# Adding five partial adjacency blocks with accumulating DMAs in HBM in place of additions on VectorE in SBUF

## The chip, the cores and the metric

The kernel runs on one core of a Trainium2 chip. The metric is the time of one launch on the device, in microseconds (us). TensorE (PE) does the matmuls, VectorE (DVE) and ScalarE (ACT) the elementwise work; GpSimd (POOL) issues the indirect and the accumulating DMAs, and SyncE (SP) issues most plain DMAs. Each engine runs its own instructions in program order; engines meet only at semaphores.

## The reference

A graph of 6250 nodes with 128 features and 106250 edges (`src`, `dst`, sorted by `dst`, one loop per node) goes through four residual blocks. Every block normalizes the rows, applies a ReLU, runs a graph network, and adds its result to `x`:

```python
h = maximum(layernorm(x), 0);  x = x + L0(h)   # edge weights from a small MLP, one convolution
h = maximum(layernorm(x), 0);  x = x + L1(h)   # two GCN convolutions, 128 -> 256 -> 128
h = maximum(layernorm(x), 0);  x = x + L2(h)   # message MLP, segment sum, update MLP
h = maximum(layernorm(x), 0);  x = x + L3(h)   # three GCN convolutions
# each convolution sums rows over the edges:
out = segment_sum(norm[:, None] * xt[src], dst, num_segments=6250)
```

After L0 the sums over the edges have no weight of their own beyond a factor per node. Six of them follow, and all six use the same matrix: for each pair of nodes, how many edges join them.

## The kernel before

**Matrix.** The nodes make `DB` = 49 blocks ("windows") of 128. The adjacency matrix lies in HBM as `adj`, fp16, one block of 128 x 6272 counts for each window w, seen as `adj_rows[w]`. Behind the 49 window blocks lie five *spare* blocks, `adj_rows[SPARE + n]`. The edges are put in by 832 indirect DMAs of GpSimd that add single counts (`scatter`, L581, in 208 groups of four); the sorted edges are cut into runs of 1024, and those edges of a run that belong to the window in which the run before it ended go to a row of a spare block instead. Which spare block is set by `SETS` = (0, 28), (28, 38), (38, 44), (44, 47), (47, 49): spare n holds such rows for the windows of set n.

**Layers.** `LAYERS` = 6 sums over the edges, q = 0 to 5. `UNITS` is the order of the work: in layer 0, each set's spare block and then its windows (54 units: 0 is spare 0, 1 to 28 are windows 0 to 27, 29 is spare 1, 30 to 39 are windows 28 to 37, 40 is spare 2, 41 to 46 windows 38 to 43, 47 is spare 3, 48 to 50 windows 44 to 46, 51 is spare 4, 52 and 53 windows 47 and 48); in layers 1 to 5 one spare block, in which all five are summed, and then the 49 windows.

**A unit on PE.** `add_sources` (L832 on) does 49 matmuls of a 128 x 128 piece of the block with 384 columns (three bf16 parts of the node table), L850 in the profile, or L842 where the block comes from `spare_sum`. A window ends with one more matmul, `add_spare` (L858), that adds what the spare unit gave. Between the thirds of a unit lies the dense work of the window before it (L870, L881, L890, L893). DVE then reduces the three parts (L1266) and makes the next table.

**Blocks on their way in.** SP loads each block in two halves, of 25 and 24 pieces, into a ring `halves` of `AR` = 5 slots. Half n goes to slot n % 5, and waits until half n - 5 has been used (`half_used`, which PE counts up after each half). In layer 0 the load of the first half of spare n also waits for as many scatters as the set n needs (`needed`; the last set waits for all). The loads are one list in the order of n, so whatever stops one stops all that follow.

**The sum of the spare blocks.** In layer 0 the halves of each spare block, once in the ring, are also copied or added into `spare_sum` in SBUF by DVE (`combine`, called by `take_spare`, L1292 and L1295). The semaphore `combined` counts these ten operations, and the load that takes over the slot of such a half waits for its operation. In layers 1 to 5 the spare unit's matmuls read `spare_sum`; nothing is loaded for it. Before layer 0 the same memory holds scratch of the stages ahead (`chunk`, `chunk_t`, `table_f`, `dst_rest`, `src_mlp`).

**GpSimd's program** is, in order: constants, 880 gathers of rows (`gather`), 832 `scatter` instructions, and nothing after them.

Of the kernel before, what the change touches and what calls it, by code (L numbers as in the profile page):

```python
# [4 lines left out]
P = 128  # L5
N = 6250
E = 106250
D = 128
MH = 64
# [5 lines left out]
CB = 5  # L15
NC = -(-NW // CB)
NB = NC * CB
CN = CB * P
# [13 lines left out]
KPAD = TPAD  # L32
# [8 lines left out]
DB = -(-N // P)  # L41

SETS = ((0, 28), (28, 38), (38, 44), (44, 47), (47, DB))
EARLIER = len(SETS) - 1
SPARE = DB
# [10 lines left out]
HALVES = ((0, 25), (25, DB))  # L56
HALF_C = 25
AR = 5
# [4 lines left out]
UNITS = [(0, w) for n, (w0, w1) in enumerate(SETS) for w in [SPARE + n, *range(w0, w1)]]  # L63
# [7 lines left out]
def after(eng, sem, value):  # L71

    if value > 0:
        eng.wait_ge(sem, value)
# [24 lines left out]
def build(nc, a, out):  # L99
# [12 lines left out]
    with ExitStack() as ctx, ExitStack() as early:  # L112
        def sb(name, shape, dt=f32, at=ctx):
            return at.enter_context(nc.sbuf_tensor(name, shape, dt))

        def sem(name):
            return ctx.enter_context(nc.semaphore(name))
# [8 lines left out]
        dinv = sb("dinv", [P, 2, NB])  # L126
        deg_ok = sb("deg_ok", [P, 2, NB])
        ident = sb("ident", [P, P])
        stats = sb("stats", [P, CB, nc.vector.BN_STATS_DIM])
        moments = sb("moments", [P, CB, nc.vector.BN_AGGR_DIM])  # L130
        rstd = sb("rstd", [P, CB])


        spare_sum = sb("spare_sum", [P, DB, P], f16)
        room = spare_sum[:, :, :].rearrange("p c j -> p (c j)").bitcast(f32)
        chunk = room[:, 0:CN].rearrange("p (b d) -> p b d", b=CB)
        chunk_t = room[:, CN:2 * CN]
        table_f = room[:, 2 * CN:3 * CN].rearrange("p (b d) -> p b d", b=CB)
        dst_rest, src_mlp = (room[:, 2 * CN + k * CB * MH:2 * CN + (k + 1) * CB * MH].rearrange("p (b m) -> p b m", b=CB)
                             for k in range(2))  # L140
# [39 lines left out]
        window_iota_b = sb("window_iota_b", [P, P], bf16, early)  # L180
        ident_b = sb("ident_b", [P, P], bf16, early)
        ones = sb("ones", [P, P], f32, early)
        in_sets = sb("in_sets", [P, EARLIER, TC], f32, early)
        in_sets_p = sb("in_sets_p", [P, EARLIER], f32, early)
        last_window_i = sb("last_window_i", [P, TC], i32, early)
        last_window = sb("last_window", [P, TC], f32, early)
        last_step = sb("last_step", [P, TC], f32, early)
# [3 lines left out]
        weight_parts = sb("weight_parts", [P, 2, S, PARTS + 1], bf16, early)  # L191
        logit = sb("logit", [P, 2, S], f32, early)
        tanh_half = sb("tanh_half", [P, 2, S], f32, early)


        with ExitStack() as first:
            step_iota = sb("step_iota", [P, KPAD], f32, first)
            window_f = sb("window_f", [P, KPAD], f32, first)
            shift = sb("shift", [P, P], f32, first)
            upto = sb("upto", [P, P], bf16, first)  # L200
# [7 lines left out]
        place_n = step_iota.ap().bitcast(i32)  # L208
# [24 lines left out]
        halves = sb("halves", [P, AR, HALF_C, P], f16)  # L233
# [92 lines left out]
        degree_roots = sem("degree_roots")  # L326

        in_sets_set = sem("in_sets_set")
        combined = sem("combined")
        spared = sem("spared")  # L330
        needed_counted = sem("needed_counted")
        needed_set = sem("needed_set")
        rows_n_set = sem("rows_n_set")
# [80 lines left out]
                skip_runtime_bounds_check_because="a step's window is at most the last one, as the merge path has it")[1]  # L414


        def half_number(u, half):
            q, w = UNITS[u]
            return 2 * (u if q == 0 else FIRST[1] + (q - 1) * DB + w) + half

        SPARE_HALVES = {half_number(UNITS.index((0, SPARE + n)), half): 2 * n + half for n in range(len(SETS)) for half in range(2)}


        def spares(u):
# [11 lines left out]
        def _(sp):  # L436
# [50 lines left out]
            for g in range(GROUPS):  # L487
# [5 lines left out]


            sp.wait_ge(added, GROUPS * S)
            halves_in = sorted((half_number(u, half), u, half) for u in range(len(UNITS)) for half in range(2)
                               if UNITS[u][0] == 0 or UNITS[u][1] < SPARE)
            for n, u, half in halves_in:
                q, w = UNITS[u]
                if (q, w, half) == (0, SPARE + EARLIER, 0):  # L500
                    for s in range(S):
                        sp.wait_ge(scattered[s], 16 * SCATTERS)
                elif q == 0 and w >= SPARE and half == 0:
                    sp.wait_ge(needed_set, 1)
                    at_least = sp.value_load(needed[0:1, w - SPARE:w - SPARE + 1], min_val=16 * RUN_TILES, max_val=16 * SCATTERS)
                    for s in range(S):
                        sp.wait_ge(scattered[s], at_least)
                c0, c1 = HALVES[half]
                after(sp, half_used, n - AR + 1)
                if n - AR in SPARE_HALVES:  # L510
                    sp.wait_ge(combined, SPARE_HALVES[n - AR] + 1)
                sp.dma_start(halves[:, n % AR, 0:c1 - c0, :].rearrange("p c j -> p (c j)"),
                             adj_rows[w, :, c0 * P:c1 * P]).then_inc(half_in[n % AR], 16)
                if q == LAYERS - 1 and half == 1 and 5 <= w < DB:
                    b = w - 5
                    sp.wait_ge(out_set, b + 1)
                    sp.dma_start(out[b * P:(b + 1) * P, :], x[:, b, :]).then_inc(out_stored, 16)
# [10 lines left out]
        def _(pool):  # L528
# [58 lines left out]
            pool.wait_ge(zeroed, 16 * (BLOCKS + 1))  # L587
            for g in range(SCATTERS):
                scatter(g)

        @block.scalar
        def _(act):
# [115 lines left out]
        def _(pe):  # L708
# [123 lines left out]
            def add_sources(u, c0, c1):  # L832
                q, w = UNITS[u]
                for c in range(c0, c1):
                    if c == 0:
                        after(pe, reduced, u - 2)
                    if q > 0 and w == SPARE:
                        if c == 0:
                            pe.wait_ge(combined, 2 * len(SETS))
                        if c == DB - 2:  # L840
                            pe.wait_ge(tabled, q * DB - 1)
                        last = nc.tensor.matmul(ps_sum[u % 3], spare_sum[:, c, :], parts[q % 2][:, c, :, :].rearrange("p t d -> p (t d)"),  # L842
                                                start=(c == 0), stop=(c == DB - 1))
                        if c == DB - 1:
                            last.then_inc(spared, 1)
                        continue
                    n = half_number(u, int(c >= HALF_C))
                    if c in (0, HALF_C):
                        pe.wait_ge(half_in[n % AR], 16 * (n // AR + 1))
                    last = nc.tensor.matmul(ps_sum[u % 3], halves[:, n % AR, c - HALF_C * (c >= HALF_C), :],  # L850
                                            parts[q % 2][:, c, :, :].rearrange("p t d -> p (t d)"),
                                            start=(c == 0), stop=(w >= SPARE and c == DB - 1))
                    if c in (HALF_C - 1, DB - 1):
                        last.then_inc(half_used, 1)
# [72 lines left out]
        def _(dve):  # L927
# [345 lines left out]
                nc.vector.tensor_tensor(to[:, 2, :], left_d[:, :], to[:, 1, :], ALU.subtract).then_inc(signal, 1)  # L1273

            def take_spare(u):
                q, w = UNITS[u]
                if q > 0:
                    dve.wait_ge(spared, q)
                else:
                    dve.wait_ge(half_used, half_number(u, 1) + 1)  # L1280
                reduce_sum(u, summed_f[:, :])
                split(summed_f[:, :], spare_parts, spare_set)
                if q == 0:
                    combine(w - SPARE, u)


            def combine(k, u):
                for half, (c0, c1) in enumerate(HALVES):
# [87 lines left out]
```

## Time and profile before

| | |
|---|---|
| time, three runs | 5155.33, 5156.97 and 5157.49 us; median 5156.97 us |
| time of the profiled execution | 5155.33 us |
| its span in the trace | 5153.6 us (1.7 us lie around it) |
| granted TensorE clock, mean | 0.771 |
| PE busy | 3960.7 us (77%) |
| DVE busy | 2755.2 us (53%) |
| POOL busy | 2182.5 us (42%) |
| scatters (L581) | 832, first start 1326.5 us, last start 2907.7 us |
| first matmul of layer 0 | 2322.67 us |
| first matmul of layer 1 | 2942.92 us |

All times inside the execution are microseconds from the start of the span. Layer 0 runs beside the last part of the scatters; layers 1 to 5 come after them.

### The profile page before, as it was taken

The numbers are of one execution on the slowest core, as the hardware profiler recorded it, in microseconds if no ns is written. First come the engines' busy times: TensorE is split into PE (matmuls) and PEld (weight loads), VectorE is DVE, ScalarE is ACT, GpSimd is POOL, SyncE is SP. The second block draws the span as 40 slices with busy tenths as digits, with TensorE's granted clock in tenths as the row PEclk, the third lists the DMA queues.
The fourth block names the chain that finished last, engine by engine and source line by source line (L and its number), as shares of the span: only waits on it lengthen the run. The fifth ranks groups of instructions, "written<-read, shape, count | busy, mean of one in ns | idle before, by whom it ended". The sixth has DMA issues, their size and how long they took to land.

```text
span 5153.6 us, 78618 instructions
## 1 busy us (share of the span) xinstructions
PE 3960.7 (77%) x24714; PEld 2757.8 (54%) x24714; DVE 2755.2 (53%) x12286; ACT 1064.1 (21%) x3150; POOL 2182.5 (42%) x1746
## 2 busy tenths in 40 slices
PE   3355555555566666529983799999999999999999
PEld 3333434433455555426652466666666666666666
DVE  4688888888888888772221244444443333332111
ACT  0122222222566666500100011111110000000000
POOL 1277777777888888888888400000000000000000
PEclk7555555555555555559996899999999999999999
DMA  2388888888655555426754455555555665665665
GB/s 69 114 256 264 256 257 266 258 258 263 144 107 108 106 108 106 71 32 164 168 138 88 131 177 176 177 161 169 165 167 175 188 193 177 193 189 181 197 200 166
DMA packets 498090, 873.95 MB, mean 170 GB/s; under 512 B 168940, under 2 KB 343612, under 8 KB 490780
## 3 DMA queue, kind: packets, MB, share of 16 engines
q1 hardware_dynamic: 330652, 779.40, 48.1%
q0 software_dynamic: 162496, 87.75, 11.7%
q8 instruction: 216, 3.54, 0.3%
q10 hardware_dynamic: 4544, 1.77, 0.2%
q14 instruction: 182, 1.49, 0.1%
HBM read 714.37 MB, written 154.34 MB: 169 GB/s over the span
## 4 chain that ended last, share of the span: by engine, by line
PE 45%; POOL 32%; issue 12%; DMA 8%; DVE 2%; SPq 0%; POOLq 0%; ACT 0%; DVEq 0%; ACTq 0%
PE ps L850 38%; POOL adj L581 19%; POOL rows L573 14%; DMA adj<-count,place 5%; DMA rows<-table,src_of 2%; PE ps L881 1%; DMA h_rows<-rows 1%; PE ps L890 1%; PE ps L858 1%; PE ps L842 1%; PE ps L893 1%; PE ps L870 0%; PE ps L763 0%; PE ps L718 0%; DVE spare_sum L1058 0%
## 5 line engine op out<-in xcount | busy, mean ns | idle before, releaser
L850 PE MATMUL ps<-parts,halves 128*128 128x384 bf16 x14651 | 2495.6, 327 | 144.1 <-DMA halves<-adj 126.1
L850 PEld LDWEIGHTS ps<-parts,halves 128*128 128x128 f16 x14651 | 1436.0, 98 | 1036.1 <-issue 133.6
L581 POOL DMA_INDIRECT adj<-count,place x832 | 1315.1, 1581 | 268.0 <-issue 230.5
L573 POOL DMA_INDIRECT rows<-table,src_of x880 | 842.4, 957 | 402.5 <-issue 256.8
L1266 DVE TENSOR_REDUCE summed_f<-ps 128x128 f32<-128x384 f32 x255 | 142.2, 558 | 1393.8 <-PE ps L858 1369.2
L782 PE MATMUL ps<-dst_mlp,onehot_t 128*128 x2640 | 367.0, 232 | 154.6 <-DVE pre L1134 99.2
L813 PE MATMUL ps<-rows,onehot 128*128 128x128 f32 x1760 | 438.0, 430 | 2.1 <-ACT onehot L658 2.1
L813 PEld LDWEIGHTS ps<-rows,onehot 128*128 128x128 f32 x1760 | 399.7, 332 | 3.5 <-ACT onehot L658 3.5
L782 PEld LDWEIGHTS ps<-dst_mlp,onehot_t 128*128 128x128 bf16 x2640 | 274.9, 104 | 236.8 <-issue 176.7
L682 ACT COPY source_t<-ps 128x128 f32<-128x128 f32 x196 | 52.2, 266 | 1665.5 <-PE ps L870 1665.5
L796 PE MATMUL ps<-weight_parts,onehot_b 128*128 128x4 bf16 x880 | 131.5, 184 | 320.7 <-DVE weight_parts L1157 318.1
L804 PE MATMUL ps<-inv_parts,low_t 128*128 128x147 bf16 x880 | 147.5, 322 | 282.4 <-DVE low_t L1185 282.4
L658 ACT ACTIVATE onehot<-distance,norm 128x128 f32<-128x128 f32 x880 | 281.0, 390 | 251.9 <-DVE norm L1199 251.9
L1206 DVE TENSOR_TENSOR acc<-acc,ps 128x128 f32 x880 | 252.7, 287 | 102.6 <-DVE acc L1206 3.2
L796 PEld LDWEIGHTS ps<-weight_parts,onehot_b 128*128 128x128 bf16 x880 | 91.7, 104 | 399.6 <-issue 377.6
L650 ACT ACTIVATE distance<-window_iota,local_dst 128x128 f32<-128x128 f32 x880 | 281.0, 390 | 9.3 <-DVE inv_parts L1178 2.2
L804 PEld LDWEIGHTS ps<-inv_parts,low_t 128*128 128x128 bf16 x880 | 83.0, 129 | 345.5 <-DVE low_t L1185 333.8
L1193 DVE SCALAR_TENSOR_TENSOR inv_all<-chunk_iota,chunk_of,ps 128x147 f32<-128x147 f32 x880 | 267.0, 356 | 0.7 <-PE ps L804 0.6
L1107 DVE SCALAR_TENSOR_TENSOR same<-key_row,key,first_weight 128x128 bf16<-128x128 f32 x832 | 243.0, 348 | 10.8 <-DMA key_row<-key_list 10.1
L625 ACT COPY onehot_t<-ps 128x512 bf16<-128x512 bf16 x220 | 128.9, 586 | 412.9 <-PE ps L773 404.9
L1125 DVE TENSOR_SCALAR onehot_b<-window_iota_b,local_dst 128x128 bf16<-128x128 bf16 x880 | 169.2, 276 | 0.0
L756 PE MATMUL ps<-ident,spare_sum 128*128 128x128 f32 x100 | 26.5, 431 | 185.3 <-DVE spare_sum L1226 109.3
(225 smaller groups left out, 3593.9 us busy)
## 6 DMA issues: line engine op xcount, KB each, us to landing
halves<-adj SPq DMA_DIRECT2D x299, 800.0 KB, 4.4
halves<-adj SPq DMA_DIRECT2D x299, 768.0 KB, 4.3
adj<-slot_of SPq DMA_DIRECT2D x54, 1568.0 KB
h_rows<-rows SPq DMA_DIRECT2D x220, 256.0 KB, 3.3
rows<-h_rows SPq DMA_DIRECT2D x220, 256.0 KB, 3.8
key_row<-key_list SPq DMA_DIRECT2D x208, 256.0 KB
low_row<-low_list SPq DMA_DIRECT2D x220, 128.0 KB, 3.4
rows<-table,src_of POOLq DMA_INDIRECT x880
```

The source lines that it names most:

```text
L573: nc.gpsimd.indirect_dma_start(out=rows_0[:, g % RING, s, :], out_offset=None, in_=table[:, :], in_offset=bass.IndirectOffsetOnAxis(ap=src ...
L581: nc.gpsimd.indirect_dma_start(out=adj[:, :], out_offset=bass.IndirectOffsetOnAxis(ap=place[:, k:k + 1], axis=0), in_=count16[:, k:k + 1], ...
L650: last = nc.scalar.activation(distance[:, g % 2, s, :], window_iota[:, :], ACT.Abs, bias=local_dst[:, k:k + 1], scale=-1.0)
L658: last = nc.scalar.activation(onehot[:, g % SUMS, s, :], distance[:, g % 2, s, :], ACT.Relu, bias=norm[:, g % NORMS, s:s + 1], scale=-4.0)
L782: last = nc.tensor.matmul(ps_mlp[:, g % 2, s, :], onehot_t[:, g % 2, s, :], dst_mlp[:, bass.ds(window[s], 1), part, :].rearrange("p o m -> ...
L796: last = nc.tensor.matmul(ps_deg[:, bass.ds(window[s] * (PARTS + 1), PARTS + 1)], onehot_b[:, g % HELD, s, :], weight_parts[:, g % 2, s, : ...
L804: last = nc.tensor.matmul(ps_inv[:, g % 2, s // 2, s % 2, :, :].rearrange("p t c -> p (t c)"), low_t[:, g % 2, s, :], inv_parts[:, :, :].r ...
L813: last = nc.tensor.matmul(products[:, g % SUMS, s, :], onehot[:, g % SUMS, s, :], rows[:, g % RING, s, :], start=True, stop=True)
L850: last = nc.tensor.matmul(ps_sum[u % 3], halves[:, n % AR, c - HALF_C * (c >= HALF_C), :], parts[q % 2][:, c, :, :].rearrange("p t d -> p ...
L1107: last = nc.vector.scalar_tensor_tensor(same[:, s, :], key_row[:, n % KEYS, s, :], key[:, n * S + s:n * S + s + 1], first_weight[:, :], AL ...
L1193: last = nc.vector.scalar_tensor_tensor(inv_all[:, s, :, :], chunk_iota[:, :, :], chunk_of[:, k:k + 1], ps_inv[:, j, s // 2, s % 2, :, :], ...
L1206: nc.vector.tensor_tensor(to, to, products[:, g % SUMS, s, :], ALU.add).then_inc(added, 1)
```

## The change

The spare blocks are summed in HBM. SP loads the halves of the five spare blocks in layer 0 as before. GpSimd, when it has issued its scatters, issues eight DMAs that add the halves of spare 1 to 4, from their slots of the ring, into spare 0 in HBM; for each half, the one of spare k + 1 waits for that of spare k. A load that takes over the slot of such a half waits for its accumulating DMA. In layers 1 to 5 the spare block is loaded from HBM into the ring like any other; its halves and those of window 0 come in turns (spare half 0, window half 0, spare half 1, window half 1), since PE does the last piece of the spare unit in the midst of window 0's. `spare_sum` and DVE's `combine` are gone, and the scratch that shared memory with it, with some constants, has buffers of its own.

```diff
-        spare_sum = sb("spare_sum", [P, DB, P], f16)
-        room = spare_sum[:, :, :].rearrange("p c j -> p (c j)").bitcast(f32)
-        chunk = room[:, 0:CN].rearrange("p (b d) -> p b d", b=CB)
-        chunk_t = room[:, CN:2 * CN]
...
+        chunk = sb("chunk", [P, CB, D])
+        chunk_t = sb("chunk_t", [P, CN])
...
-        combined = sem("combined")
-        spared = sem("spared")
+        combined = [[sem(f"combined{n}_{half}") for half in range(2)] for n in range(EARLIER)]
...
         def half_number(u, half):
             q, w = UNITS[u]
-            return 2 * (u if q == 0 else FIRST[1] + (q - 1) * DB + w) + half
-
-        SPARE_HALVES = {half_number(UNITS.index((0, SPARE + n)), half): 2 * n + half for n in range(len(SETS)) for half in range(2)}
+            k = u - FIRST[q]
+            return 2 * FIRST[q] + 2 * half + k if q > 0 and k < 2 else 2 * u + half
+
+        SPARE_HALVES = {half_number(UNITS.index((0, SPARE + n)), half): (n - 1, half) for n in range(1, len(SETS)) for half in range(2)}
...
-            halves_in = sorted((half_number(u, half), u, half) for u in range(len(UNITS)) for half in range(2)
-                               if UNITS[u][0] == 0 or UNITS[u][1] < SPARE)
+            halves_in = sorted((half_number(u, half), u, half) for u in range(len(UNITS)) for half in range(2))
...
                 after(sp, half_used, n - AR + 1)
+                if (q, w) == (1, SPARE):
+                    sp.wait_ge(combined[EARLIER - 1][half], 16)
                 if n - AR in SPARE_HALVES:
-                    sp.wait_ge(combined, SPARE_HALVES[n - AR] + 1)
+                    k, its = SPARE_HALVES[n - AR]
+                    sp.wait_ge(combined[k][its], 16)
...
             for g in range(SCATTERS):
                 scatter(g)
 
+            pool.wait_ge(half_used, 2)
+            for n, (k, half) in SPARE_HALVES.items():
+                c0, c1 = HALVES[half]
+                pool.wait_ge(half_in[n % AR], 16 * (n // AR + 1))
+                if k > 0:
+                    pool.wait_ge(combined[k - 1][half], 16)
+                nc.gpsimd.dma_start(adj_rows[SPARE, :, c0 * P:c1 * P],
+                                    halves[:, n % AR, 0:c1 - c0, :].rearrange("p c j -> p (c j)"),
+                                    accum_op=ALU.add, max_dma_last_dim=4096).then_inc(combined[k][half], 16)
...
-                    if q > 0 and w == SPARE:
-                        if c == 0:
-                            pe.wait_ge(combined, 2 * len(SETS))
-                        if c == DB - 2:
-                            pe.wait_ge(tabled, q * DB - 1)
-                        last = nc.tensor.matmul(ps_sum[u % 3], spare_sum[:, c, :], parts[q % 2][:, c, :, :].rearrange("p t d -> p (t d)"),
-                                                start=(c == 0), stop=(c == DB - 1))
+                    if q > 0 and w == SPARE and c == DB - 2:
+                        pe.wait_ge(tabled, q * DB - 1)
                     last = nc.tensor.matmul(ps_sum[u % 3], halves[:, n % AR, c - HALF_C * (c >= HALF_C), :],
...
-                if q > 0:
-                    dve.wait_ge(spared, q)
-                else:
-                    dve.wait_ge(half_used, half_number(u, 1) + 1)
+                dve.wait_ge(half_used, half_number(u, 1) + 1)
                 reduce_sum(u, summed_f[:, :])
                 split(summed_f[:, :], spare_parts, spare_set)
-                if q == 0:
-                    combine(w - SPARE, u)
-
-            def combine(k, u):
-                for half, (c0, c1) in enumerate(HALVES):
-                    n = half_number(u, half)
-                    dve.wait_ge(half_in[n % AR], 16 * (n // AR + 1))
-                    if k == 0:
-                        nc.vector.tensor_copy(spare_sum[:, c0:c1, :], halves[:, n % AR, 0:c1 - c0, :]).then_inc(combined, 1)
-                    else:
-                        dve.wait_ge(combined, 2 * k)
-                        nc.vector.tensor_tensor(spare_sum[:, c0:c1, :], spare_sum[:, c0:c1, :], halves[:, n % AR, 0:c1 - c0, :],
-                                                ALU.add).then_inc(combined, 1)
```

## Rows read from the trace of the kernel before

**Rows 1.** The page's chain that ended last: shares by engine, then by line.

```profile
PE 45%; POOL 32%; issue 12%; DMA 8%; DVE 2%; SPq 0%; POOLq 0%; ACT 0%; DVEq 0%; ACTq 0%
PE ps L850 38%; POOL adj L581 19%; POOL rows L573 14%; DMA adj<-count,place 5%; DMA rows<-table,src_of 2%; PE ps L881 1%; DMA h_rows<-rows 1%; PE ps L890 1%; PE ps L858 1%; PE ps L842 1%; PE ps L893 1%; PE ps L870 0%; PE ps L763 0%; PE ps L718 0%; DVE spare_sum L1058 0%
```

**Rows 2.** PE's waits, 2300 to 3000 us: total us, times, longest.

```profile
PE ps L850 <- DMA halves<-adj: 126.1, 4, 83.1
```

**Rows 3.** PE's timeline in layer 0: start us, us, what, [idle before <-releaser].

```profile
2587.36 0.33 PE L858 MATMUL ps<-spare_parts,slot_of 128*128 128x384 bf16 x1
2600.11 4.90 PE L850 MATMUL ps<-parts,halves 128*128 128x384 bf16 x17 [12.42 <-DMA halves<-adj]
...
2619.17 2.93 PE L850 MATMUL ps<-parts,halves 128*128 128x384 bf16 x17
2621.93 0.27 PE L870 MATMUL ps<-ident,source 128*128 128x128 f32 x1
2622.04 2.93 PE L850 MATMUL ps<-parts,halves 128*128 128x384 bf16 x17
...
2701.11 0.33 PE L858 MATMUL ps<-spare_parts,slot_of 128*128 128x384 bf16 x1
2784.58 4.83 PE L850 MATMUL ps<-parts,halves 128*128 128x384 bf16 x17 [83.14 <-DMA halves<-adj]
...
2795.44 8.13 PE L850 MATMUL ps<-parts,halves 128*128 128x384 bf16 x49
...
2849.02 0.33 PE L858 MATMUL ps<-spare_parts,slot_of 128*128 128x384 bf16 x1
2850.84 2.92 PE L850 MATMUL ps<-parts,halves 128*128 128x384 bf16 x17 [1.50 <-DMA halves<-adj]
...
2886.01 0.33 PE L858 MATMUL ps<-spare_parts,slot_of 128*128 128x384 bf16 x1
2915.32 4.32 PE L850 MATMUL ps<-parts,halves 128*128 128x384 bf16 x17 [28.98 <-DMA halves<-adj]
...
2925.67 8.13 PE L850 MATMUL ps<-parts,halves 128*128 128x384 bf16 x49
...
2942.92 2.93 PE L842 MATMUL ps<-parts,spare_sum 128*128 128x384 bf16 x17
```

**Rows 4.** GpSimd's timeline: the end of the scatters.

```profile
2907.74 1.56 POOL L581 DMA_INDIRECT adj<-count,place  x1 [0.30 <-issue]
```

**Rows 5.** Line L581, scatters, 2625 to 2912 us: ns min/median/max; idle us, times.

```profile
L581 POOL DMA_INDIRECT adj<-count,place x146: 1555/1561/2730, 2623.8 to 2907.7; - x146
  DMA adj<-count,place: 14.9, 13
```

**Rows 6.** L581 by stretch: POOL busy (instructions), PE clock, DMA share, GB/s.

```profile
2701.00:2784.00 83.00, 69.60 (x45) 0.53 0.25 11
2784.00:2886.00 102.00, 78.10 (x50) 0.98 0.63 165
```

**Rows 7.** DMA issues: KB each, median us from issue to landing.

```profile
halves<-adj SPq DMA_DIRECT2D x299, 800.0 KB, 4.4
h_rows<-rows SPq DMA_DIRECT2D x220, 256.0 KB, 3.3
```

**Rows 8.** The chain in order of time: the longest landing of a scatter on it.

```profile
2804.50 9.79 DMA adj<-count,place
```

**Rows 9.** Who touches the ring `halves` on DVE: ns min/median/max, first and last start.

```profile
L1295 DVE TENSOR_TENSOR spare_sum<-spare_sum,halves x8: 1751/1786/1821, 2614.8 to 2931.0; 128x3200 f16<-128x3200 f16 x4, 128x3072 f16<-128x3072 f16 x4
L1292 DVE COPY spare_sum<-halves x2: 942/974/1006, 2335.2 to 2336.1; 128x3200 f16<-128x3200 f16 x1, 128x3072 f16<-128x3072 f16 x1
```

**Rows 10.** Layers 1 to 5 by stretch: PE, PEld, DVE, ACT, POOL busy, PE clock, DMA share, GB/s.

```profile
2943.00:3330.00 387.00, 387.00 (x2501) 254.91 (x2500) 176.30 (x629) 45.37 (x164) 0.00 (x0) 1.00 0.56 174
3330.00:4800.00 1470.00, 1470.00 (x9393) 949.46 (x9392) 522.45 (x1788) 96.60 (x336) 0.00 (x0) 1.00 0.57 179
```

More of the change, by code:

```diff
@@ L131, in build @@
         rstd = sb("rstd", [P, CB])
-        spare_sum = sb("spare_sum", [P, DB, P], f16)
-        room = spare_sum[:, :, :].rearrange("p c j -> p (c j)").bitcast(f32)
-        chunk = room[:, 0:CN].rearrange("p (b d) -> p b d", b=CB)
-        chunk_t = room[:, CN:2 * CN]
-        table_f = room[:, 2 * CN:3 * CN].rearrange("p (b d) -> p b d", b=CB)
-        dst_rest, src_mlp = (room[:, 2 * CN + k * CB * MH:2 * CN + (k + 1) * CB * MH].rearrange("p (b m) -> p b m", b=CB)
-                             for k in range(2))
+        table_f = sb("table_f", [P, CB, D])
         w_mlp_cat = sb("w_mlp_cat", [P, 2 * MH])
@@ L182, in build @@
         ones = sb("ones", [P, P], f32, early)
+        shift = sb("shift", [P, P], f32, early)
         in_sets = sb("in_sets", [P, EARLIER, TC], f32, early)
         in_sets_p = sb("in_sets_p", [P, EARLIER], f32, early)
+        upto = sb("upto", [P, P], bf16, early)
         last_window_i = sb("last_window_i", [P, TC], i32, early)
@@ L193, in build @@
         tanh_half = sb("tanh_half", [P, 2, S], f32, early)
+        dst_rest = sb("dst_rest", [P, CB, MH], f32, early)
+        src_mlp = sb("src_mlp", [P, CB, MH], f32, early)
         with ExitStack() as first:
@@ L198, in build @@
             window_f = sb("window_f", [P, KPAD], f32, first)
-            shift = sb("shift", [P, P], f32, first)
-            upto = sb("upto", [P, P], bf16, first)
             rows_n = sb("rows_n", [P, 2, TC, P], f32, first)
@@ L207, in build @@
             spare_row = sb("spare_row", [P, SLOTS, RUN_TILES], f32, first)
-        place_n = step_iota.ap().bitcast(i32)
+            place_n = sb("place_n", [P, KPAD], i32, first)
         src_i, dst_i = (rows_n[:, e, :, :].rearrange("p c j -> p (c j)").bitcast(i32) for e in range(2))
@@ L834, in add_sources @@
                 for c in range(c0, c1):
-                    if c == 0:
-                        after(pe, reduced, u - 2)
-                    if q > 0 and w == SPARE:
-                        if c == 0:
-                            pe.wait_ge(combined, 2 * len(SETS))
-                        if c == DB - 2:
-                            pe.wait_ge(tabled, q * DB - 1)
-                        last = nc.tensor.matmul(ps_sum[u % 3], spare_sum[:, c, :], parts[q % 2][:, c, :, :].rearrange("p t d -> p (t d)"),
-                                                start=(c == 0), stop=(c == DB - 1))
-                        if c == DB - 1:
-                            last.then_inc(spared, 1)
-                        continue
                     n = half_number(u, int(c >= HALF_C))
@@ L849, in add_sources @@
                         pe.wait_ge(half_in[n % AR], 16 * (n // AR + 1))
+                    if c == 0:
+                        after(pe, reduced, u - 2)
+                    if q > 0 and w == SPARE and c == DB - 2:
+                        pe.wait_ge(tabled, q * DB - 1)
                     last = nc.tensor.matmul(ps_sum[u % 3], halves[:, n % AR, c - HALF_C * (c >= HALF_C), :],
@@ L1275, in take_spare @@
             def take_spare(u):
-                q, w = UNITS[u]
-                if q > 0:
-                    dve.wait_ge(spared, q)
-                else:
-                    dve.wait_ge(half_used, half_number(u, 1) + 1)
+                dve.wait_ge(half_used, half_number(u, 1) + 1)
                 reduce_sum(u, summed_f[:, :])
                 split(summed_f[:, :], spare_parts, spare_set)
-                if q == 0:
-                    combine(w - SPARE, u)
-            def combine(k, u):
-                for half, (c0, c1) in enumerate(HALVES):
-                    n = half_number(u, half)
-                    dve.wait_ge(half_in[n % AR], 16 * (n // AR + 1))
-                    if k == 0:
-                        nc.vector.tensor_copy(spare_sum[:, c0:c1, :], halves[:, n % AR, 0:c1 - c0, :]).then_inc(combined, 1)
-                    else:
-                        dve.wait_ge(combined, 2 * k)
-                        nc.vector.tensor_tensor(spare_sum[:, c0:c1, :], spare_sum[:, c0:c1, :], halves[:, n % AR, 0:c1 - c0, :],
-                                                ALU.add).then_inc(combined, 1)
             def take_sums(u):
```

## The prediction

> **What bounds the kernel now.** I read the chain that ended last first [rows 1]: most of it is PE's matmuls and GpSimd's scatters and gathers, and almost none is DVE. The kernel is therefore two long runs, one behind the other: GpSimd until its last scatter ends, then PE. Where they overlap is layer 0, so I read PE's waits there next. PE waits for halves of blocks four times, 126.1 us together [rows 2], and PE's timeline shows where [rows 3]: 12.4 us ahead of spare 1 (until 2600.11 us), 83.1 us ahead of spare 2 (until 2784.58), 1.5 us ahead of spare 3 (until 2850.84) and 29.0 us ahead of spare 4 (until 2915.32). These are the places where a set's windows need more scatters than have been done. The last scatter starts at 2907.74 and takes 1.56 us [rows 4], so it ends at 2909.3, and PE resumes 6.0 us later, 4.4 us of which a plain load takes [rows 7]. What the reader is to see: before 2909.3 GpSimd sets the pace, and PE has used the time by doing 51 of the 54 units of layer 0; after 2909.3 only units 51 to 53 are left, 27.6 us, and layer 1 starts at 2942.92. From there on PE is busy in the whole of each stretch at full clock, with the DMA engines at 0.56 to 0.57 [rows 10]: PE bounds layers 1 to 5.
>
> **The change part by part.**
>
> *The additions move to GpSimd's queue, behind all scatters.* This is the part that counts. The first slot that matters is that of spare 1's first half. Unit u has halves 2u and 2u + 1, so spare 1 (unit 29) has halves 58 and 59, and its slots are taken over by halves 63 and 64. Half 63 is the second half of unit 31 (window 29). Its load now waits for the accumulating DMA of half 58, and GpSimd gets to that DMA only when it has issued the 832nd scatter. SP's loads are one list in order, so behind half 63 stand all other loads of layer 0. The windows 30 to 46, which the scatters of before had long allowed, wait as well.
>
> Where does PE stop? Unit 31 begins at 2619.17. Its first 17 matmuls and a transpose take 2.87 us (to 2622.04), eight more at 2.76 / 17 = 0.162 us take 1.30 [rows 3]: PE has used half 62 at 2623.3 and stands still from there.
>
> When does it go on? (a) The last scatter ended at 2909.3. It may end earlier now: from 2623.8 to its last start the 146 scatters waited 13 times, 14.9 us, for an earlier scatter to land [rows 5], against a normal gap of 0.30 us each [rows 4], so 14.9 - 13 x 0.3 = 11.0 us are extra. They lie in the stretches with loads: from 2701 to 2784, with 11 GB/s moving, 45 scatters fit in 83 us (1.84 us each), from 2784 to 2886, with 165 GB/s, 50 in 102 us (2.04) [rows 6]. With no loads in flight I take the whole 11.0 us off: 2898.3. Bounds: nothing gained (2909.3), or all 146 at 1.86 us, 145 x 1.86 = 269.7 of 283.9 us, which gains 14 us (2895). (b) GpSimd issues the DMA. No plain DMA of GpSimd is in the trace; the nearest is a scatter of 128 rows, 1.56 us, and a row of 6400 bytes may need two descriptors, 3.1 us. I take 2.3. (c) The accumulating DMA: 800 KB are read from the slot, 800 KB from HBM, and 800 KB are written. The trace has none of this kind. From below it costs what the load of the same half costs, 4.4 us [rows 7]. From above, three such passes one after another, 13.2 us, and on top of them the longest landing of a scatter, the only accumulating DMA there is, 9.8 us [rows 8]: 23 us. A store of 256 KB lands in 3.3 us [rows 7], so stores are nearer to the loads than to the upper end; I take 10. (d) Load of half 63: 4.4. PE resumes at 2898.3 + 2.3 + 10 + 4.4 = 2915.0. (e) Half 64 waits for the second accumulating DMA, which shares the engines with the first; PE needs it one half later, about 4.6 us. I put 2 us for it (0 to 8.8, another two loads).
>
> For term (c) the Trainium skill, page "DMA: Bandwidth & Descriptors", section on the anatomy of a DMA on GpSimd's path, has a fit for plain copies, 2.0 us plus the bytes at 436 GB/s, which for 819,200 bytes is an estimate of 3.9 us; no run here shows it for an accumulating DMA, and with it the sum would be 6 us less.
>
> What is then left to do? All that PE did from the middle of unit 31 on, without its waits [rows 3]: 2623.3 to 2701.27 (the `add_spare` that ends unit 39 starts at 2701.11 and takes one pitch, 0.16; so below too), 77.9; spare 2, 2784.58 to 2795.44, 10.9 less 1.9, as its first 17 matmuls took 4.83 against 2.93 us after the wait: 9.0; to 2849.18, 53.7; spare 3 and its windows, 2850.84 to 2886.17, 35.3; spare 4 and its windows, 2915.32 to 2942.92, 27.6 less 1.4 (4.32 against 2.93): 26.2. Together 202.1 us, and 1.9 once for the restart after the long wait, as behind the 83.1 us. Layer 1 then starts at 2915.0 + 2 + 202.1 + 1.9 = 3121.0, against 2942.9: **178.1 us later**.
>
> *The other six accumulating DMAs.* Spares 2 to 4 come after the scatters now, so GpSimd issues theirs as soon as the halves land. Work that hides them: a unit takes (2701.27 - 2619.17) / 9 = 9.12 us [rows 3], a half of it 4.56; it is asked for four halves, 18.2 us, ahead of its use and lands 13.8 ahead; its slot's next half is wanted 5 x 4.56 = 22.8 us behind that use and needs 4.4 to load. So an accumulating DMA may take 13.8 + 22.8 - 4.4 - 2.3 (issue), about 30 us, before PE waits. At 10 us, or 23, I cost it at nothing. The first loads of layer 1 (halves 107 on) hang on spare 4's in the same way.
>
> *DVE's ten operations go*: 8 x 1.786 + 2 x 0.974 = 16.2 us [rows 9] of an engine that PE's half matmuls do not wait for there (all four waits are on DMAs [rows 2]): nothing gained.
>
> *Ten more loads, two for each of layers 1 to 5.* Each takes 4.4 us [rows 7]; the loads of a unit (2 x 4.4 = 8.8 us from issue to landing, overlapping) run beside PE with 0.43 of the DMA time free [rows 10]. The new order of halves at a seam gives PE each half in the order in which it uses it, and asks for it four halves ahead, as before. I cost it at nothing. If that cover were gone: rival 2. *Buffers of their own* for the scratch change no operation and no wait: nothing.
>
> **Sum.** The profiled execution took 5155.3 us, 1.6 below the median of the runs (5157.0), less than I can predict. 5155.3 + 178.1 = 5333.4. Its own range, from the bounds: low, gain 14, issue 1.6, 4.4, no (e): 2895.3 + 1.6 + 4.4 + 4.4 + 204.0 = 3109.7, +166.8, 5322; high, 2909.3 + 3.1 + 23 + 4.4 + 8.8 + 204.0 = 3152.6, +209.7, 5365.
>
> **The rivals.**
>
> 1. *The accumulating DMAs are slow*, over the 30 us from which the ring feels them. At 40 us the first costs 30 more than my 10 and each of the three later spares 10: 5333 + 30 + 30 = 5393. For it: a single scatter of 256 bytes a row can take 9.8 us to land [rows 8], and nothing in the trace moves 800 KB in this way. Against it: the data are long rows. Chance 0.08.
>
> 2. *The ten loads show.* If each is bare, 10 x 4.4 = 44 us more: 5377. For it, in layers 1 to 5 the DMA engines are over half busy; against it, PE has no wait at all there and 0.43 is free [rows 10]. Chance 0.05. The Trainium skill ("DMA: Bandwidth & Descriptors", "Issuing engines are not separate DMA queues") says that DMAs from different engines share the same 16 DMA engines and interleave; so far the trace agrees, as scatters beside 165 GB/s of loads come at 2.04 us instead of 1.84.
>
> 3. *The other side: the hold in the ring never bites.* That needs the last scatter to be out before half 63 is due, at 2623 instead of 2909; from that point on only the gain is left, the 11 us of the scatters' waits: 5144. What could speed them so is the end of DVE's use of SBUF beside GpSimd, but that is 16.2 us in all [rows 9], and scatters keep to 1.84 us where DVE and DMA are quiet [rows 6]. Chance 0.02 for faster, and 0.02 for something like it that ends within 0.2% (0.2%, 10 us, is about what a measurement of this kernel can tell from no change).
>
> **How the numbers follow.** Forecast 0.83, slow accumulation 0.08, bare loads 0.05, the other side 0.04. The predicted time is the forecast's, 5333. The range for 8 in 10: from a little under its low end, 5318, to past rival 2, 5385. Slower: 0.83 + 0.08 + 0.05 = 0.96.
>
> **What the profile of the changed kernel would show.** Right: PE's four waits in layer 0 become one of about 290 us, from 2623 to about 2915, in the middle of unit 31; the chain goes through all scatters, one accumulating DMA, one load, and then PE alone for some 204 us of layer 0; the last scatter ends near 2898; layers 1 to 5 take 2210 us with no wait for halves. Each could fail by itself: a last scatter at 2909 (term a), an accumulating DMA far from 10 us (c), waits at spares 2 to 4 (rival 1), waits at the seams of layers (rival 2). The prediction as a whole is wrong if PE goes on past 2623 us, that is, if the load of half 63 goes out while scatters are still being issued.

## The result: 3.1% slower, with one wait of 283 us in layer 0

The changed kernel takes 5319.01 us (median of four runs, 5316.95 to 5319.71) against 5157.23 us of the kernel before in the same comparison: ratio 1.0312, 95% interval 1.0294 to 1.0331, 161.8 us more. The forecast was 5333 us in 5318 to 5385. The profiled execution took 5320.09 us with a span of 5318.4, 164.8 us over that of before, and the steps below are measured in it.

PE's waits from 2300 to 3200 us (total, times, longest), which answer to [rows 2]:

```profile
PE ps L852 <- DMA halves<-adj: 291.1, 2, 283.2
```

Four waits have become two, and one of them holds 283.2 us. Together they are 165.0 us longer than the four of before (291.1 against 126.1), as much as the span has grown. The page of the whole execution has 291.1 us of waiting for halves too, so there is none in layers 1 to 5. PE's timeline shows the place; it answers to [rows 3] (start, us, what, idle before):

```profile
2596.54 5.01 PE L852 MATMUL ps<-parts,halves 128*128 128x384 bf16 x17 [7.92 <-DMA halves<-adj]
...
2615.70 2.93 PE L852 MATMUL ps<-parts,halves 128*128 128x384 bf16 x17
2618.47 0.27 PE L872 MATMUL ps<-ident,source 128*128 128x128 f32 x1
2618.57 1.46 PE L852 MATMUL ps<-parts,halves 128*128 128x384 bf16 x8
2903.20 3.06 PE L852 MATMUL ps<-parts,halves 128*128 128x384 bf16 x9 [283.16 <-DMA halves<-adj]
2906.05 1.06 PE L883 MATMUL ps<-source_t,w_L_gnn_W 128*128 128x128 f32 x4
...
3107.70 2.93 PE L852 MATMUL ps<-parts,halves 128*128 128x384 bf16 x17
```

The 17 and 8 matmuls ahead of the wait are the 25 of half 62: PE stops in the middle of unit 31, before half 63. The first matmul of layer 1 stands at 3107.70 us instead of 2942.92. The nine matmuls behind the wait take 3.06 us, 0.34 each against 0.17 in the rows above: the granted clock from 2903 to 2906 us was 0.50, the lower of its two levels (1.2 of 2.4 GHz). GpSimd's timeline answers to [rows 4]; L597 is the accumulating DMA:

```profile
2888.28 1.55 POOL L580 DMA_INDIRECT adj<-count,place  x1 [0.31 <-issue]
2889.26 3.15 POOL L597 DMA_DIRECT2D adj<-halves  x2
2969.39 1.19 POOL L597 DMA_DIRECT2D adj<-halves  x1 [76.98 <-DMA halves<-adj]
2974.96 1.20 POOL L597 DMA_DIRECT2D adj<-halves  x1 [4.38 <-DMA halves<-adj]
```

The first two go out on the heels of the last scatter, the next two when spare 2 is loaded. The chain that ended last (start, us) gives the length of the links between the last scatter and PE:

```profile
2889.26 8.27 DMA adj<-halves
2897.60 5.55 DMA halves<-adj
2903.20 3.06 PE ps L852 x9
```

By stretch (PE, PEld, DVE, ACT, POOL busy, clock, DMA share, GB/s), answering to [rows 6, 10]:

```profile
2623.00:2891.00 268.00, 0.00 (x0) 0.00 (x0) 0.00 (x0) 0.00 (x0) 224.40 (x146) 0.50 0.22 0
2891.00:2915.00 24.00, 11.80 (x62) 7.37 (x63) 2.49 (x8) 0.89 (x3) 1.41 (x2) 0.65 0.94 268
3106.00:3500.00 394.00, 394.00 (x2547) 259.65 (x2546) 177.64 (x633) 46.26 (x167) 0.00 (x0) 1.00 0.57 177
3500.00:4965.00 1465.00, 1465.00 (x9360) 946.21 (x9359) 521.12 (x1785) 95.70 (x333) 0.00 (x0) 1.00 0.59 183
```

For 268 us only GpSimd works. In layers 1 to 5, where ten more halves are loaded, PE is busy throughout; from the first matmul of layer 1 to the end it is 5318.4 - 3107.7 = 2210.7 us, and 5153.6 - 2942.9 = 2210.7 before. The ten loads cost nothing.

### The profile page after: what moved, and what is told of

Read it like the earlier page. It is cut to its first block, busy times and chain, and to the rows that moved or that the text cites. A ratio compares the mean times of both kernels' runs of the same rounds, so it can differ in the third digit from the quotient of the medians.

```text
span 5318.4 us, 78624 instructions
## 1 busy us (share of the span) xinstructions
PE 3964.7 (75%) x24714; PEld 2761.0 (52%) x24714; DVE 2736.9 (51%) x12276; ACT 1064.6 (20%) x3150; POOL 2181.6 (41%) x1754
## 4 chain that ended last, share of the span: by engine, by line
PE 47%; POOL 34%; issue 11%; DMA 5%; DVE 2%; SPq 0%; ACT 0%; POOLq 0%; DVEq 0%; ACTq 0%
PE ps L852 41%; POOL adj L580 22%; POOL rows L572 13%; DMA rows<-table,src_of 2%; PE ps L883 1%; DMA h_rows<-rows 1%; DMA adj<-count,place 1%; PE ps L892 1%; PE ps L860 1%; PE ps L895 1%; PE ps L872 0%; PE ps L773 0%; PE ps L728 0%; DVE chunk L1060 0%; PE ps L724 0%
## 5 line engine op out<-in xcount | busy, mean ns | idle before, releaser
L852 PE MATMUL ps<-parts,halves 128*128 128x384 bf16 x14896 | 2534.6, 326 | 309.0 <-DMA halves<-adj 291.1
L852 PEld LDWEIGHTS ps<-parts,halves 128*128 128x128 f16 x14896 | 1459.5, 98 | 1213.7 <-DMA halves<-adj 291.8
L766 PE MATMUL ps<-ident,chunk 128*128 128x128 f32 x100 | 26.5, 430 | 183.9 <-DVE chunk L1228 107.9
```

## The experiments

Unless said otherwise an experiment is an edit of the changed kernel; a time is a median, and the ratio is to the kernel before in the same comparison.

### e1: the accumulating DMAs of spares 1 to 3 among the scatters

`accumulate(k, half)` issues one of the eight DMAs, with its own waits as they were; those of spare 4 still follow the last scatter.

```diff
+            ahead_of = {171: 0, 195: 1, 203: 2}
+            for g in range(SCATTERS):
+                for half in range(2) if g in ahead_of else ():
+                    accumulate(ahead_of[g], half)
+                scatter(g)
...
```

> The changed kernel with one thing moved: GpSimd issues the accumulating DMAs of spare 1, 2 and 3 among the scatters (ahead of scatter groups 171, 195 and 203 of 208), by when the halves are in; those of spare 4 stay behind the last scatter. All eight accumulating DMAs, the ring's waits for them and the ten more loads stay. Theory (place in GpSimd's queue): PE has no long wait in the middle of unit 31, its four waits come back where the kernel before had them, layer 1 starts within 5 us of 2943, and the time is that of the kernel before plus at most 7 us for six DMA issues of 1.2 us on GpSimd: 5150 to 5165 us. Rival (the accumulating DMAs, the held slots or the ten loads cost by themselves): the time stays at 5200 us or above.

5159.19 us against 5154.95: ratio 1.0008, interval 0.9999 to 1.0017. With all its parts but the place in the queue, the change cannot be told from the kernel before. PE's long waits:

```profile
2597.17 5.62 PE L857 MATMUL ps<-parts,halves 128*128 128x384 bf16 x17 [7.20 <-DMA halves<-adj]
2628.64 3.06 PE L857 MATMUL ps<-parts,halves 128*128 128x384 bf16 x9 [7.22 <-DMA halves<-adj]
2783.91 4.56 PE L857 MATMUL ps<-parts,halves 128*128 128x384 bf16 x17 [74.72 <-DMA halves<-adj]
2815.94 3.06 PE L857 MATMUL ps<-parts,halves 128*128 128x384 bf16 x9 [8.98 <-DMA halves<-adj]
...
2917.54 4.31 PE L857 MATMUL ps<-parts,halves 128*128 128x384 bf16 x17 [19.86 <-DMA halves<-adj]
```

There are six in all (a last one of 1.96 us is left out), not four as expected. The waits ahead of nine matmuls are those in the middle of a unit, 7.2 us for half 63 and 9.0 us for half 85, since the accumulating DMAs that they hang on are issued a little late. They cost nothing: PE had to wait for scatters before the next spare block anyway. Layer 1 starts at 2945.13 us, 2.2 behind the kernel before, and the span ends 2210.7 us later, as before; rival 2 of the prediction, the ten loads, falls with that. The accumulating DMAs are not free, though. The last scatter starts at 2910.1 us, against 2888.3 in the changed kernel and 2907.7 in the kernel before. e3, below, which has the loads but none of these DMAs among the scatters, has 2895.8. So the six cost GpSimd some 14 us, twice the 7 that I had expected, while e3 without them is 12 us ahead of the kernel before. The equal times are a balance of the two.

### e2: only spare 1's among the scatters

```diff
+            ahead_of = {171: 0}
```

> As e1, but only spare 1's two accumulating DMAs go among the scatters (ahead of group 171); those of spares 2 to 4 stay behind the last one. Theory: PE now gets past unit 31 and stops in the middle of unit 42, whose second half (85) takes over the slot of spare 2's first half; the last scatter ends near 2895, PE resumes 13 us later at 2908, and 103 us of layer 0 plus 2 for the restart are left, so layer 1 starts near 3013 and the time is near 5227 us (5212 to 5240). Rival (the cost lies in the accumulating DMAs or the loads, not in what stands behind them): no halfway time, the same as the changed kernel, 5319.

5229.74 us, ratio 1.0145 (1.0129 to 1.0160). The halfway time is there, 2.7 us from the expected one, and so is the halfway stop (the profiled execution was the slowest of the four, with a span of 5236.1 us; its last scatter starts at 2905.2 us, later than the 2895 that I expected):

```profile
2791.31 4.85 PE L857 MATMUL ps<-parts,halves 128*128 128x384 bf16 x17 [74.52 <-DMA halves<-adj]
2920.03 3.06 PE L857 MATMUL ps<-parts,halves 128*128 128x384 bf16 x9 [105.37 <-DMA halves<-adj]
```

The nine matmuls behind the 105.4 us are the first of the second half of unit 42, up to the end of a third: which block is held follows from which slot is held.

### e3: the spare blocks read from HBM, the slots of the ring not held

The loads no longer wait for the accumulating DMAs. These wait, as an addition, until all scatters have landed, since some scatters go into the blocks that they read.

```diff
-                if n - AR in SPARE_HALVES:
-                    k, its = SPARE_HALVES[n - AR]
-                    sp.wait_ge(combined[k][its], 16)
...
+            for s in range(S):
+                pool.wait_ge(scattered[s], 16 * SCATTERS)
...
                 nc.gpsimd.dma_start(adj_rows[SPARE, :, c0 * P:c1 * P],
-                                    halves[:, n % AR, 0:c1 - c0, :].rearrange("p c j -> p (c j)"),
+                                    adj_rows[SPARE + 1 + k, :, c0 * P:c1 * P],
```

> The changed kernel, but the accumulating DMAs read spare 1 to 4 from HBM and not from the slots of the ring, so no load waits for them in layer 0; they all stay behind the last scatter, and their chain of four is waited for only by layer 1's spare block. Theory (it is the hold of the slots that turns the late place in the queue into a stall): layer 0 runs as in the kernel before; after the last scatter at about 2909 come four accumulating DMAs in a chain, 8 to 12 us each, and a load, so layer 1 starts at about 2955 to 2970 instead of 2943: 5165 to 5185 us. Rival (accumulating DMAs behind the scatters cost whatever they hold): 5300 us or more.

5161.62 us, ratio 1.0016 (1.0006 to 1.0025): 3 us better than the expected span. All eight accumulating DMAs are still behind the last scatter, yet 155 us of the 162 are gone. So it is the slot held until then that stops the loads. What the late place costs by itself is a chain of four (start, us), with PE behind it:

```profile
2899.46 14.74 DMA adj<-adj
...
2914.49 11.36 DMA adj<-adj
...
2926.14 8.87 DMA adj<-adj
...
2935.29 9.70 DMA adj<-adj
...
2945.06 6.45 DMA halves<-adj
...
2951.56 5.62 PE ps L850 x17
```

Layer 1 starts at 2951.56, 18.7 us after PE was ready for it. The time shows only part of these 18.7 us, as the last scatter started 11.9 us sooner than in the kernel before (2895.8 against 2907.7 us).

### e6: the kernel before with DVE's additions cut down

This is an edit of the kernel before. Eight of its ten operations on `spare_sum` add one piece instead of 25 or 24, so the sum of the spare blocks lacks the rest.

```diff
-                        nc.vector.tensor_tensor(spare_sum[:, c0:c1, :], spare_sum[:, c0:c1, :], halves[:, n % AR, 0:c1 - c0, :],
+                        nc.vector.tensor_tensor(spare_sum[:, c0:c0 + 1, :], spare_sum[:, c0:c0 + 1, :], halves[:, n % AR, 0:1, :],
```

> The kernel before, with DVE's eight additions of the spare blocks cut to one of 25 or 24 pieces each (the sums of the spare blocks are left out but for that piece), so DVE's 1.8 us operations beside GpSimd are gone while the loads of layer 0 stay. The changed kernel's last scatter started 19.5 us earlier than that of the kernel before. Theory (traffic of the loads delays scatters): the last scatter still starts at 2902 us or later, time within 6 us of the kernel before. Rival (DVE's additions held GpSimd back): last scatter near 2890, time some 15 us under the kernel before, about 5140.

5150.87 us, ratio 0.9992 (0.9982 to 1.0001): not to be told from no change. The last scatter starts at 2900.0 us, between the two expectations. The kernel before shows directly what an addition beside a scatter does (start, us; the median scatter takes 1.56 us):

```profile
2614.83 3.49 DVE L1295 TENSOR_TENSOR spare_sum<-spare_sum,halves 128x3200 f16<-128x3200 f16 x2
2616.66 3.10 POOL L581 DMA_INDIRECT adj<-count,place  x1 [0.30 <-issue]
...
2799.09 3.48 DVE L1295 TENSOR_TENSOR spare_sum<-spare_sum,halves 128x3200 f16<-128x3200 f16 x2
2799.61 2.73 POOL L581 DMA_INDIRECT adj<-count,place  x1 [0.30 <-issue]
```

A third one, at 2864.16 us, took 2.72 us. The three are 3.9 us longer together than three others. In e6, where the additions are short, no scatter from 2612 us on took more than 1.7 us, and none in the changed kernel did.

In the groups of instructions, all 832 scatters stand as follows (busy us, mean ns, idle us and what ended it). The kernel before:

```profile
L581 POOL DMA_INDIRECT adj<-count,place x832 | 1315.1, 1581 | 268.0 <-issue 230.5 <-DMA adj<-count,place 37.5
```

The same row of e6:

```profile
L581 POOL DMA_INDIRECT adj<-count,place x832 | 1308.5, 1573 | 267.1 <-issue 243.6 <-DMA adj<-count,place 23.5
```

Of e3, with no additions, but with the loads:

```profile
L577 POOL DMA_INDIRECT adj<-count,place x832 | 1307.7, 1572 | 260.1 <-issue 223.8 <-DMA adj<-count,place 36.3
```

And of the changed kernel, with neither from 2620 us on:

```profile
L580 POOL DMA_INDIRECT adj<-count,place x832 | 1302.5, 1566 | 257.0 <-issue 249.7 <-DMA adj<-count,place 7.3
```

Busy and idle together are 1583.1, 1575.6, 1567.8 and 1559.5 us. Cutting the additions down gives 7.5 us, of which the 3.9 above are seen, and taking the loads away from e3 gives 8.3. These are differences of one profile each; e4 and e5, which are the changed kernel up to its last scatter, have 1558.9 and 1560.8 us against its 1559.5. That the additions slow scatters beside them is shown; that all of the 7.5 us is theirs, and all of the 8.3 the loads', is not. A remainder stays open: the median scatter took 1561 ns in the first two profiles and 1553 or 1554 ns in the last two, 6.7 us over 832, and the same happens between e1 (1554) and e2 (1562), where nothing of the scatters differs before the second spare block. No run here says what sets these 8 ns.

### e4 and e5: slots held three and six times as long

```diff
+            for k in range(EARLIER):
+                for again in range(3):
...
+                        last = again == 2
+                        nc.gpsimd.dma_start(adj_rows[SPARE if last else SPARE + 1 + k, :, c0 * P:c1 * P],
```

> The changed kernel with every accumulating DMA preceded by two of the same size in a chain (into the spare block already summed, which nobody reads again), so a slot is held three times as long, about 3 x 8.3 = 25 us, still under the 30 us that the ring was reckoned to bear. Theory: only the first hold shows, twice 8.3 us: 5319 + 17 = 5336 us (5330 to 5345), no wait of PE at spares 2 to 4. Rival (the ring feels every hold, 4 x 17 us): 5387 us.

> As e4, with chains of six, about 50 us each: over the 30 us. Theory: the first hold costs five more, 41 us, and each of the three later spares the 20 us over 30: 5319 + 41 + 60 = 5420 us (5395 to 5445), with PE waits in the windows behind spares 2 and 3 and at the start of layer 1. Rival (the ring bears them all): 5360. Rival (it feels each hold in full): 5319 + 4 x 41 = 5483.

Three: 5353.32 us, ratio 1.0383 (1.0366 to 1.0400). Six: 5462.41 us, ratio 1.0593 (1.0576 to 1.0611). Against the kernel before that is 195.0 and 304.1 us, so 33 and 142 more than the change: more than forecast in both, where 17 and 101 had been expected and the ranges ended at 26 and 126. The time of e5 lies nearer to its second rival's 5483 than to the forecast's 5420, so the traces have to decide. PE's timeline in e4, at its waits from the long one on:

```profile
2919.33 3.06 PE L859 MATMUL ps<-parts,halves 128*128 128x384 bf16 x9 [301.71 <-DMA halves<-adj]
3023.64 1.78 PE L859 MATMUL ps<-parts,halves 128*128 128x384 bf16 x9 [3.36 <-DMA halves<-adj]
3090.89 1.64 PE L859 MATMUL ps<-parts,halves 128*128 128x384 bf16 x9 [2.70 <-DMA halves<-adj]
3132.96 3.06 PE L859 MATMUL ps<-parts,halves 128*128 128x384 bf16 x9 [6.58 <-DMA halves<-adj]
```

And in e5:

```profile
2948.09 3.06 PE L859 MATMUL ps<-parts,halves 128*128 128x384 bf16 x9 [328.54 <-DMA halves<-adj]
3078.76 2.95 PE L859 MATMUL ps<-parts,halves 128*128 128x384 bf16 x9 [29.53 <-DMA halves<-adj]
3171.66 3.06 PE L859 MATMUL ps<-parts,halves 128*128 128x384 bf16 x9 [28.73 <-DMA halves<-adj]
3242.46 3.01 PE L859 MATMUL ps<-parts,halves 128*128 128x384 bf16 x9 [32.68 <-DMA halves<-adj]
```

The long wait has grown by 18.5 us in e4 and by 45.4 in e5. The expectation for e4 of no wait behind it was wrong. The form of the theory, a hold of which the ring hides a part, stands all the same; a link was mis-sized. In e5 the first and the sixth accumulating DMA of spare 2's first half were issued at

```profile
3013.78 1.20 POOL L603 DMA_DIRECT2D adj<-halves  x1 [75.13 <-DMA halves<-adj]
...
3063.21 1.20 POOL L603 DMA_DIRECT2D adj<-halves  x1 [2.72 <-DMA adj<-halves]
```

five links in 49.4 us, 9.9 us each beside the loads, not the 8.3 of the idle stretch. Six are 59 us; PE waited 29.5 of them, so the ring hid about 30 us, which is what the prediction worked out. Felt in full, the three later holds would have cost some 50 us each and not 30. In e4 the three links of the same half took 31.7 us, just past that bound, and the three later waits are short (3.4, 2.7, 6.6 us). In the changed kernel each later slot is held for one link, of 10 to 13 us, and PE waits for none.

### e7 and e8: both remedies at once

e7 is e1 with the source of e3; e8 also makes one DMA of a block's two halves.

```diff
+                nc.gpsimd.dma_start(adj_rows[SPARE, :, 0:DB * P], adj_rows[SPARE + 1 + k, :, 0:DB * P],
+                                    accum_op=ALU.add, max_dma_last_dim=4096).then_inc(combined[k][0], 16)
```

> e1 and e3 together: the accumulating DMAs of spares 1 to 3 are issued among the scatters as in e1, and all read HBM as in e3, so the ring holds nothing and only spare 4's two DMAs stay behind the last scatter. In e3 layer 1 waited 18.7 us for the end of a chain of four (14.7, 11.4, 8.9 and 9.7 us); with one link left behind the scatters, and a load of 6.5 us, layer 1's spare block should be in before PE wants it, 35 us after the last scatter. Theory: no wait of PE at the start of layer 1; the last scatter comes some 7 us later than in e3 (six issues of 1.15 us), near 2903, so layer 1 starts near 2940 and the time is 5148 to 5154 us, 1 to 7 us under the kernel before. Rival (accumulating DMAs beside the scatters slow these by as much as DVE's additions did): 5155 to 5160, no gain.

> As e7, with one accumulating DMA for a whole spare block in place of two for its halves: four issues instead of eight. Theory: three issues fewer among the scatters, at 1.15 us each about 3 us less than e7 if a whole block's issue costs no more than a half's, the same as e7 if it costs double; layer 1 still does not wait. Rival (a whole block's DMA takes over 30 us, so layer 1 waits for spare 4's): up to 10 us more than e7.

e7: 5166.62 us, ratio 1.0021 (1.0012 to 1.0030). e8: 5169.63 us, ratio 1.0027 (1.0016 to 1.0038). The step that I had expected is there, layer 1 does not wait (PE's last wait in e7 ends at 2923.84, ahead of spare 4). But the rival was right, and more than right: the last scatter starts at 2916.29 in e7 against 2895.78 in e3. From the first scatter's start to the last one's, e3 takes 1566.0 us, e1 1579.4 and e7 1589.0. GpSimd's timeline of e7 shows where a large part of it goes:

```profile
2610.09 3.06 POOL L590 DMA_DIRECT2D adj<-adj  x2
2613.46 1.66 POOL L577 DMA_INDIRECT adj<-count,place  x1 [0.31 <-issue]
...
2619.15 1.54 POOL L577 DMA_INDIRECT adj<-count,place  x1 [0.30 <-issue]
2630.00 1.55 POOL L577 DMA_INDIRECT adj<-count,place  x1 [9.31 <-DMA adj<-count,place]
```

Four scatters are issued behind the two accumulating DMAs. By the program, the fifth must wait until the first of these four has landed: it waits 9.3 us, and 9.2 us in the same way behind the next pair. In e1, where the accumulating DMAs read SBUF, the longest such wait is 2.8 us, and in the kernel before 2.3. The issues of the DMAs show the difference (in e7, then in e1; KB, us to landing):

```profile
adj<-adj POOLq DMA_DIRECT2D x1, 768.0 KB, 17.2
adj<-halves POOLq DMA_DIRECT2D x1, 768.0 KB, 11.5
```

Both are the second of the first pair. In e7 it lands at 2628.1 us and the waiting scatter starts at 2630.0; in e1 it lands at 2626.3 and the scatter starts at 2627.2. In both the small DMAs land only behind the large ones ahead of them, and with HBM as source the large ones take longer. The Trainium skill ("DMA: Bandwidth & Descriptors", "Two DMAs through the same engine are not ordered") says that within one queue of one DMA engine descriptors start in order; the traces agree with that, but no run here keeps this order apart from the mere sharing of the DMA engines.

e8 saves no time by its fewer issues. It was expected 3 us under e7 or level with it, and is 3 us over it, with intervals that overlap. The rival's reason for it is not there: PE's last wait ends at 2927.73, ahead of spare 4, so layer 1 does not wait. But a whole block took up to 18.9 us to land, and two scatters waited 10.6 us behind such DMAs. None of these versions beats the kernel before.

## Why the prediction was right, and where its terms were off

**Where the wait goes: right.** The wait for the slot of half 58, the stop after half 62 and the list of loads held behind half 63 are all in the timeline, and e1, e2 and e3 show the two conditions apart: the place behind the scatters, and the slot held until then. One detail was wrong: the four waits did not become one but two, as the wait ahead of spare 1 lies before the stop and stayed (7.9 us, 12.4 before). PE stopped at 2620.0 us instead of 2623.3; that it stopped sooner costs nothing.

**Term (a), the scatters' gain: too small.** I took 11.0 us, all for the loads that are gone, and bounds of 0 to 14. The last scatter starts at 2888.28 instead of 2907.74, 19.5 us sooner and out of my bounds. In the stretch that I summed over, the last 146 scatters, the gain is 14.5 us: they take 269.5 us from the first start to the last, against 283.9 [rows 5]. That is the 11.0 us of waits, which are all gone, 2.3 us of the two scatters that stood beside DVE's additions there, and 1.2 us of the 8 ns a scatter that stay unexplained. So part of the slowness that I read as the loads' from [rows 6] was the additions', whose end I costed at nothing because PE does not wait for them; but they slow GpSimd, which sets the pace there. The other 5.0 us lie ahead of that stretch, where I did not look: the first scatter starts 4.1 us later, and the 686 up to 2620 us take 9.1 us less. No run here shows all of what these 9.1 are; one scatter beside an addition is 1.5 of them, and 8 ns a scatter would be 5.5.

**Terms (b) and (c), issue and accumulating DMA: 12.3 us forecast, 7.8 measured**, from the end of the last scatter (2889.8) to the load (2897.6). The DMA takes 8.27 us from the start of its issue to its landing, inside my 4.4 to 23; two issues take 3.15 us, and the first overlaps the last scatter's end; one alone takes 1.2, although each row does go as two packets, of 3200 bytes. The fit that the Trainium skill has in "DMA: Bandwidth & Descriptors", in its section on the anatomy of a DMA on GpSimd's path, would give 3.9 us for a plain copy of this size, an estimate. No run here has a plain copy on GpSimd's queue, but for the accumulating DMA the estimate is under half of what was measured, and the measurement decides.

**Term (d), the load: 5.55 us** instead of 4.4, while the second accumulating DMA runs beside it until 2901.3 us (the DMA share is 0.94 in that stretch); that this is the cause is not shown. **Term (e), half 64: nothing** instead of 2 us; PE has no wait behind half 63. **What was left of layer 0: 204.5 us** (2903.20 to 3107.70), 204.0 forecast.

Together: 8.5 us from (a), 4.5 from (b) and (c), 2 from (e), less 1.2 from (d) and 0.5 from the rest, is 13.3 us, the difference between 3121.0 and 3107.7. **The later accumulating DMAs, the ten loads and the separate buffers: nothing**, as forecast; e4 and e5 confirm the 30 us behind the first of these, and the 2210.7 us from layer 1 on, the same in both kernels, the other two.

**The rivals.** Slow accumulating DMAs: 8.3 to 12.9 us in the changed kernel, not over 30. The scatter on which I rested this rival does not move 256 bytes a row, as I wrote, but one count of two bytes to each of 128 places. Bare loads: none. The other side needed scatters that end 286 us sooner; they ended 19.5 us sooner.

## What to carry to other kernels

A buffer handed to an engine for one more job is free only when that engine's program reaches the job: look at what stands ahead of it in that queue, and at what stands behind the load that takes the buffer over. Here neither the job (8 us) nor its late place cost much alone (e3: 18.7 us of waiting, 0.16% in the time); a slot still held for 269 us behind someone else's work, from PE's stop to the accumulating DMA, cost 3.1%. And an operation off the critical path may still slow the engine that is on it: three of GpSimd's scatters took 2.7 to 3.1 us beside DVE's additions instead of 1.56.

## What the runs showed of the hardware

- An accumulating DMA from SBUF into HBM took, in the changed kernel, 8.3 us (800 KB) and 11.3 us (768 KB, the second of the pair) from issue to landing right behind the scatters, and 10.0 to 12.9 us once the loads of layer 0 ran again; from HBM into HBM 8.1 to 21.4 us (e3). One issue by itself took GpSimd 1.2 us, less than a scatter's 1.55; two together took 3.15.
- Small indirect DMAs issued behind such a pair on GpSimd's queue land behind it: waits of 9.3 and 9.2 us with HBM as source (e7), up to 2.8 us with SBUF (e1), at most 2.3 us without such DMAs (the kernel before).
- Scatters that GpSimd issued while DVE added two fp16 tensors in SBUF took 3.10, 2.73 and 2.72 us instead of 1.56 (the kernel before); with the additions cut down (e6) there were none of these.
- TensorE stood at a granted clock of 0.50 in the 268 us of its wait and ran its next nine matmuls at 0.34 us each; from 2910.5 us on, at a granted clock of 1.00, they took 0.17 again. After waits of 7 and 9 us (e1) the nine took 3.06 us too, at a granted clock of 0.50, so this small cost comes with short waits as well.
